# A graph layer's edge stage: VectorE's one-hots in two parts, and the low part of the window one turn later

## The chip, the cores and the metric

The kernel runs on one core of a Trainium2 chip. The metric is the time on the device in microseconds (us), the median of several runs. Engines are named as in the profile: PE is TensorE (PEld its weight loads), DVE is VectorE, ACT is ScalarE, POOL is GpSimd, SP is SyncE.

## The reference

50,000 nodes with 128 features, 50,000 edges sorted by destination. All in float32:

```python
msg_in = jnp.concatenate([h[src], h[dst], w[:, None]], axis=1)
msg = jax.nn.relu(msg_in @ W1 + b1) @ W2 + b2
agg = jax.ops.segment_max(msg, dst, num_segments=n)
deg = jax.ops.segment_sum(jnp.ones((dst.shape[0],), jnp.int32), dst, num_segments=n)
agg = jnp.where((deg > 0)[:, None], agg, jnp.zeros((), h.dtype))
upd_in = jnp.concatenate([h, agg], axis=1)
y = jax.nn.relu(upd_in @ U1 + c1) @ U2 + c2
out = layernorm(x + y)          # h is x
```

## The kernel before, in words

The 50,000 edges are cut into 98 chunks of 512. Two stages follow each other: the edge stage (about 30 to 535 us) makes the messages and their running maxima and stores them as rows in msg_rows; the node stage (about 540 us to the end) picks for each node the row where its run of edges ends, and computes the update and the layer norm. The change touches the edge stage only. (A branch called general, for other graphs, is not run.)

In the edge stage each chunk passes these steps:

- POOL gathers the 512 source rows with four indirect DMAs (gather, L287) into one of four slots of src_rows. For chunk c it waits until chunk c-4 has been transposed.
- PE transposes them into src_ps (turn_rows, L825); ACT copies that to src_hi, rounded (src_columns, L481); DVE makes the rest, src_lo = src_ps - src_hi (src_rest, L650). Values are split so, in a high and a low part, for three products in a fast format.
- Destination rows are not gathered. Since edges are sorted, a chunk's destinations lie in a window of 640 rows, loaded by SP in one piece (window, L365). ACT rounds it to window_hi (split_window, L474), DVE makes window_lo = window - window_hi (L669, 128x640). DVE also writes one-hot matrices `pick` from the places of the edges (L665): five comparisons per chunk, of 284, 228, 328, 356 and 100 columns, one for each of the window's five tiles. PE multiplies them with both window parts into hi_ps and lo_ps (pick_rows, L837), and ACT copies these to dst_hi and dst_lo (L487, L488).
- PE makes the hidden layer in hid_ps: one product for the weights' row and biases (L853), then six (layer_1, L843 to L845). ACT makes hid_hi (hidden, L494), DVE hid_lo from hid_ps and hid_hi (hidden_rest, L656). hid_ps is one bank: the next L853 waits for hid_lo.
- PE makes the messages in msg_ps (layer_2), ACT moves them with the bias to spare_ps (messages, L500), DVE runs the maximum over them in a scan (run_maximum, L680), PE transposes the maxima (turn_maxima, L871), ACT copies them to max_rows (L508) and issues their store (L513). DVE writes the node number beside them (node_column, L689, 4 columns).

Each engine runs a software pipeline written out by hand: `pipeline(engine, [(lag, step), ...])`. In turn t an engine does its steps in the order of the list, each for chunk t - lag, and waits on semaphores in front of each step. Engines execute strictly in order. The lists before the change:

```python
pipeline(pe, [(2, layer_1), (1, pick_rows), (5, turn_maxima), (3, layer_2), (0, turn_rows)])
pipeline(act, [(4, messages), (1, src_columns), (2, hidden), (0, split_window), (1, dst_columns), (5, message_rows), (6, store)])
pipeline(dve, [(4, run_maximum), (1, src_rest), (2, hidden_rest), (0, pick_columns), (5, node_column)])
pipeline(sp, [(0, load), (1, load_weights), (2, load_restarts)])
```

POOL has no list in this stage; it issues gathers one after the other. SP loads window and places (L365, L366) for a slot once s_lo says that window_lo of the chunk four before is made. `pick` and window_lo have two buffers, so DVE waits on s_picked for the chunk two before. In PE's turn, pick_rows of chunk t-1 waits on s_pick and s_lo, and turn_rows of chunk t on s_src_lo of chunk t-1.

Of the kernel before, what the change touches and what calls it, by code (L numbers as in the profile page):

```python
# [5 lines left out]
def gnn_layer(nc, x, src, dst, edge_weight, W1, b1, W2, b2, U1, c1, U2, c2, src_cols, dst_near, dst_grid, dst_cols, next_cols, w_rows_in, x_cols, out):  # L6
# [19 lines left out]
    ALU, ACT, AX = mybir.AluOpType, mybir.ActivationFunctionType, mybir.AxisListType  # L26
# [17 lines left out]
    BANDS = ((0, 0, 284), (3, 284, CH), (1, 28, 356), (2, 156, CH), (4, 412, CH))  # L44
# [21 lines left out]
    with ExitStack() as ctx:  # L66
        def sb(name, shape, dt):
            return ctx.enter_context(nc.sbuf_tensor(name, shape, dt))
# [4 lines left out]
        def sem(name):  # L73
            return ctx.enter_context(nc.semaphore(name))
# [54 lines left out]
        restart, place = sb("restart", [P, SLOTS, CH], BF16), sb("place", [P, SLOTS, CH], F16)  # L129
        window = sb("window", [P, SLOTS, 5, D], F32)  # L130
        window_hi, window_lo = sb("window_hi", [P, SLOTS, 5, D], F32R), sb("window_lo", [P, 2, 5, D], F32R)
        pick = sb("pick", [P, 2, PICKS], F32R)
        bases = sb("bases", [1, 2 * NC], I32)
        win_row_i = sb("win_row_i", [P, 5], I32)
        win_row = sb("win_row", [P, 5], F32)
# [35 lines left out]
        s_base_T, s_base, s_hi, s_lo, s_pick, s_picked = (sem(n) for n in ("s_base_T", "s_base", "s_hi", "s_lo", "s_pick", "s_picked"))  # L171
# [37 lines left out]
        def pipeline(eng, stages, tail=P):  # L209

            depth = max(lag for lag, _ in stages)
            head = SLOTS * (-(-(depth + SLOTS) // SLOTS))
            rest = head + (NC - SLOTS - head) // SLOTS * SLOTS

            def turn(t, turn_slot):  # L220
                for lag, step in stages:
                    c = t - lag
                    if isinstance(t, int) and not 0 <= c < NC:
                        continue
                    step(c, (turn_slot - lag) % SLOTS, tail if isinstance(c, int) and c == NC - 1 else P)

            for t in range(head):
                turn(t, t % SLOTS)
            with eng.Fori(head, rest - SLOTS + 1, SLOTS) as t:
                for k in range(SLOTS):  # L230
                    turn(t + k, k)
            for t in range(rest, NC + depth):
                turn(t, t % SLOTS)
# [17 lines left out]
        def later(c, lag):  # L251

            return not isinstance(c, int) or c >= lag

        def banded(bands):

            at = 0
            for tile, first, end in bands:
                yield tile, first, end, slice(at, at + end - first)
                at += end - first  # L260

        def landed(c, slot, slots, per=1):

            return ((c - slot % slots) // slots + 1) * 16 * per
# [314 lines left out]
        def _(dve):  # L579
# [26 lines left out]
            at = CH + 7 * GRID  # L606
            for n, (j, limit) in enumerate(AT_LEAST + BELOW):
                last = dve.tensor_scalar(flags[:, at + n:at + n + 1], dst_f[:, j:j + 1], dst_f[:, 0:1], float(limit), ALU.subtract,
                                         ALU.is_lt if n < len(AT_LEAST) else ALU.is_ge)
# [35 lines left out]
            def windowed():  # L645
# [13 lines left out]
                def pick_columns(c, slot, parts):  # L659
                    two = slot % 2  # L660
                    dve.wait_ge(s_place_in[slot], landed(c, slot, SLOTS))
                    if later(c, 2):
                        dve.wait_ge(s_picked, c - 1)
                    for tile, first, end, at in banded(BANDS):
                        last = dve.tensor_scalar(pick[:, two, at], place[:, slot, first:end], win_row[:, tile:tile + 1], None, ALU.is_equal)  # L665
                    last.then_inc(s_pick, 1)
                    dve.wait_ge(s_hi, c + 1)
                    flat = "p k f -> p (k f)"
                    dve.tensor_tensor(window_lo[:, two, :, :].rearrange(flat), window[:, slot, :, :].rearrange(flat),  # L669
                                      window_hi[:, two, :, :].rearrange(flat).bitcast(F32), ALU.subtract).then_inc(s_lo, 1)  # L670
# [13 lines left out]
                def node_column(c, slot, parts):  # L684
# [3 lines left out]
                        dve.wait_ge(s_beyond, 16)  # L688
                    dve.tensor_copy(max_rows[:, slot % 2, :, D], end_node[:, bass.ds(c, 1), :].rearrange("p a q -> p (a q)")).then_inc(s_column, 1)  # L689

                pipeline(dve, [(4, run_maximum), (1, src_rest), (2, hidden_rest), (0, pick_columns), (5, node_column)])


                dve.wait_ge(s_found, 16)
# [54 lines left out]
            def general():  # L749
# [52 lines left out]
                tiles(dve, update)  # L802

            choose(dve, general, windowed)

        @block.tensor
# [192 lines left out]
```

## Time and profile before

| | |
|---|---|
| median of 3 runs | 973.79 us (972.58 to 974.87) |
| the profiled execution | 974.47 us, of which the span is 972.4 us |
| mean granted TensorE clock | 0.989 of full speed |
| busy: PE, DVE, ACT, POOL | 909.7, 842.5, 769.6, 543.0 us |
| gathers on POOL (L287) | 392, 384.8 us busy |

The span runs from the first to the last instruction; the execution's own time is 2.1 us more. Busy time says little here, because each stage has its own limit: four engines share the edge stage closely. The views to read are the chain that ended last, the waits of that stage, and the timeline of a turn. In the timeline a row gives its start, its duration, the engine, the line and the tile written and read; brackets hold the idle time before it and what ended it. Consecutive instructions of DVE overlap a little at their ends (the next starts before the last has ended), so spacings between starts are what a turn adds up from.

### The profile page before, as it was taken

To read this page: it belongs to the slowest core of one execution; us is meant where nothing else is said; L and a number is where in the kernel's file an instruction comes from. 1 tells how busy PE (TensorE), PEld (TensorE's weight loads), DVE (VectorE), ACT (ScalarE), POOL (GpSimd) and SP (SyncE) were. 2 spreads that over 40 slices of the span, in tenths; PEclk is the share of its full clock that TensorE was granted. 3 is DMA by queue.
4 is the path that set the end of the run, shared out by engine and by line. 5 is a ranking of instruction groups with operands and counts; after the bars stand their busy time and mean duration, and the time that the engine had idled before them with its cause. 6 is when DMAs were issued, how large, how long until landed. Compare 5 with 4: busy or idle time off the path is not lost.

```text
span 972.4 us, 22241 instructions
## 1 busy us (share of the span) xinstructions
PE 909.7 (94%) x4808; PEld 706.0 (73%) x4808; DVE 842.5 (87%) x2707; ACT 769.6 (79%) x1570; POOL 543.0 (56%) x507
## 2 busy tenths in 40 slices
PE   0699999999999999999998599999999999999996
PEld 0588888778777887787786477777777777777774
DVE  6599999998989999999997578888888888888885
ACT  0477878777778777777776389999999999999997
POOL 7577777777777777777772233333333333333331
PEclk9999999999999999999999699999999999999999
DMA  7768887777888878887873657777777777777772
GB/s 183 185 174 236 231 228 230 218 211 222 228 219 211 232 227 229 227 214 226 225 230 110 174 157 203 209 201 206 203 209 202 203 209 204 208 197 209 204 210 94
DMA packets 216761, 199.28 MB, mean 205 GB/s; under 512 B 19233, under 2 KB 172000, under 8 KB 216730
## 3 DMA queue, kind: packets, MB, share of 16 engines
q1 hardware_dynamic: 187990, 145.23, 55.4%
q0 software_dynamic: 12624, 25.92, 11.4%
q10 hardware_dynamic: 16116, 27.81, 7.7%
q14 instruction: 22, 0.18, 0.1%
q8 instruction: 9, 0.15, 0.1%
HBM read 145.21 MB, written 53.67 MB: 205 GB/s over the span
## 4 chain that ended last, share of the span: by engine, by line
PE 52%; POOL 28%; issue 10%; DMA 6%; DVE 3%; ACT 1%; SPq 0%; DVEq 0%; ACTq 0%
POOL src_rows L287 28%; PE src_ps L904 9%; PE hid_ps L896 9%; PE lo_ps L888 7%; PE hi_ps L888 6%; DMA src_rows<-in_x_dram,src_idx 4%; PE hid_ps L843 4%; PE hid_ps L845 3%; PE hid_ps L844 3%; PE lo_ps L837 1%; PE src_ps L825 1%; PE hi_ps L837 1%; PE spare_ps L914 1%; PE msg_ps L914 1%; PE small_ps L914 1%
## 5 line engine op out<-in xcount | busy, mean ns | idle before, releaser
L287 POOL DMA_INDIRECT src_rows<-in_x_dram,src_idx x392 | 384.8, 982 | 126.7 <-issue 114.5
L314 POOL TENSOR_TENSOR window_lo<-ewindow,window_hi 128x640 fp32r<-128x640 f32 x98 | 152.6, 1557 | 283.2 <-DVE pick L715 279.6
L665 DVE TENSOR_SCALAR pick<-place,win_row 128x284 fp32r<-128x284 f16 (+4 forms) x490 | 149.0, 369 | 5.4 <-issue 5.4
L715 DVE TENSOR_SCALAR pick<-count,ewin_node 128x264 fp32r<-128x264 f16 (+4 forms) x490 | 139.5, 353 | 4.7 <-PE lo_ps L888 4.7
L680 DVE TENSOR_TENSOR_SCAN max_T<-restart,max_T,spare_ps 128x512 f32<-128x512 bf16 x97 | 123.7, 1275 | 17.9 <-ACT spare_ps L500 16.6
L888 PE MATMUL hi_ps<-pick,window_hi 128*128 128x264 f32 (+4 forms) x490 | 129.5, 286 | 8.7 <-issue 8.7
L494 ACT ACTIVATE hid_hi<-hid_ps 128x512 fp32r<-128x512 f32 x98 | 58.8, 600 | 94.2 <-PE hid_ps L845 94.2
L837 PE MATMUL hi_ps<-pick,window_hi 128*128 128x284 f32 (+4 forms) x490 | 131.2, 286 | 0.8 <-DVE window_lo L669 0.8
L837 PE MATMUL lo_ps<-pick,window_lo 128*128 128x284 f32 (+4 forms) x490 | 129.0, 299 | 0.0
L888 PE MATMUL lo_ps<-pick,window_lo 128*128 128x264 f32 (+4 forms) x490 | 128.6, 295 | 0.0
L904 PE MATMUL src_ps<-hid_T,u 128*128 128x512 f32 x196 | 106.0, 623 | 1.7 <-DVE max_T L722 1.0
L888 PEld LDWEIGHTS hi_ps<-pick,window_hi 128*128 128x128 f32 x490 | 93.0, 190 | 13.2 <-issue 8.9
L896 PE MATMUL hid_ps<-x_T,u1a 128*128 128x512 f32 x196 | 101.3, 599 | 0.0
L837 PEld LDWEIGHTS hi_ps<-pick,window_hi 128*128 128x128 f32 x490 | 93.8, 191 | 6.1 <-DVE pick L665 1.2
L837 PEld LDWEIGHTS lo_ps<-pick,window_lo 128*128 128x128 f32 x490 | 93.9, 192 | 4.4
L888 PEld LDWEIGHTS lo_ps<-pick,window_lo 128*128 128x128 f32 x490 | 93.2, 190 | 4.5
L528 ACT ACTIVATE src_hi<-hi_ps 128x512 fp32r<-128x512 f32 x98 | 58.6, 597 | 35.2 <-PE lo_ps L888 35.2
L825 PE MATMUL src_ps<-ident,src_rows 128*128 128x128 f32 x392 | 61.8, 281 | 23.7 <-issue 16.2
L656 DVE SCALAR_TENSOR_TENSOR hid_lo<-hid_ps,hid_hi 128x512 fp32r<-128x512 f32 x98 | 67.4, 688 | 17.6 <-ACT hid_hi L494 16.1
L522 ACT ACTIVATE window_hi<-ewindow 128x640 fp32r<-128x640 f32 x98 | 74.6, 761 | 9.3 <-DMA ewindow<-msg_rows 9.3
L825 PEld LDWEIGHTS src_ps<-ident,src_rows 128*128 128x128 f32 x392 | 46.3, 142 | 46.3 <-DMA src_rows<-in_x_dram,src_idx 22.6
L669 DVE TENSOR_TENSOR window_lo<-window,window_hi 128x640 fp32r<-128x640 f32 x98 | 79.8, 814 | 0.0
(139 smaller groups left out, 2152.7 us busy)
## 6 DMA issues: line engine op xcount, KB each, us to landing
ewindow<-msg_rows SPq DMA_DIRECT2D x98, 330.0 KB, 3.9
window<-in_x_dram SPq DMA_DIRECT2D x98, 320.0 KB
msg_rows<-max_rows ACTq DMA_DIRECT2D x98, 264.0 KB
x_T<-in_x_cols_dram SPq DMA_DIRECT2D x98, 256.0 KB, 3.2
out_dram<-out_rows SPq DMA_DIRECT2D x97, 256.0 KB, 3.3
place<-place_rows SPq DMA_DIRECT2D x98, 128.0 KB
restart<-restart_rows SPq DMA_DIRECT2D x98, 128.0 KB
src_rows<-in_x_dram,src_idx POOLq DMA_INDIRECT x392
```

The source lines that it names most:

```text
L287: pool.indirect_dma_start(out=src_rows[:, slot, q, :], out_offset=None, in_=x[:, :], in_offset=bass.IndirectOffsetOnAxis(ap=src_idx[:, c, ...
L314: pool.tensor_tensor(window_lo[:, slot % 2, :, :], ewindow[:, slot, :, 0:D], window_hi[:, slot, :, :].bitcast(F32), ALU.subtract).then_inc ...
L522: act.activation(window_hi[:, slot, :, :], ewindow[:, slot, :, 0:D], ACT.Copy).then_inc(s_ehi, 1)
L665: last = dve.tensor_scalar(pick[:, two, at], place[:, slot, first:end], win_row[:, tile:tile + 1], None, ALU.is_equal)
L669: dve.tensor_tensor(window_lo[:, two, :, :].rearrange(flat), window[:, slot, :, :].rearrange(flat), window_hi[:, two, :, :].rearrange(flat ...
L680: dve.tensor_tensor_scan(max_T[:, two, :], restart[:, slot, :], spare_ps[:, :], max_T[:, 1 - two, CH - 1:CH] if later(c, 1) else RESTART, ...
L715: last = dve.tensor_scalar(pick[:, two, at], count[:, first:end], ewin_node[:, two, tile:tile + 1], None, ALU.is_equal)
L825: last = pe.transpose(src_ps[:, q * P:(q + 1) * P], src_rows[:, slot, q, :], ident[:, :])
L837: last = pe.matmul(bank[:, first:end], part[:, two, tile, :], pick[:, two, at], start=(tile == 0), stop=(tile == 4))
L888: last = pe.matmul(bank[:, first:end], part[:, place_of, tile, :], pick[:, two, at], start=(tile == 0), stop=(tile == 4))
L896: pe.matmul(hid_ps[:, :], u1a[:, :], x_T[:, slot, :], start=True, stop=False)
L904: pe.matmul(src_ps[:, :], u2[:, :], hid_T[:, slot % 2, :], start=True, stop=True).then_inc(s_y_mm, 1)
```

## The change

Only DVE's program in the edge stage changes. The step pick_columns makes the first three one-hots of chunk t; a new step pick_last makes the last two and signals s_pick. The subtraction window_lo becomes a step of its own, window_rest, with lag 1, at the head of the turn. Between them stand steps that read PSUM.

```diff
-                    for tile, first, end, at in banded(BANDS):
-                        last = dve.tensor_scalar(pick[:, two, at], place[:, slot, first:end], win_row[:, tile:tile + 1], None, ALU.is_equal)
+                    for tile, first, end, at in list(banded(BANDS))[0:3]:
+                        dve.tensor_scalar(pick[:, two, at], place[:, slot, first:end], win_row[:, tile:tile + 1], None, ALU.is_equal)
+
+                def pick_last(c, slot, parts):
+                    for tile, first, end, at in list(banded(BANDS))[3:5]:
+                        last = dve.tensor_scalar(pick[:, slot % 2, at], place[:, slot, first:end], win_row[:, tile:tile + 1], None, ALU.is_equal)
                     last.then_inc(s_pick, 1)
+
+                def window_rest(c, slot, parts):
+                    two = slot % 2
                     dve.wait_ge(s_hi, c + 1)
+                    if later(c, 2):
+                        dve.wait_ge(s_picked, c - 1)
                     flat = "p k f -> p (k f)"
                     dve.tensor_tensor(window_lo[:, two, :, :].rearrange(flat), window[:, slot, :, :].rearrange(flat),
                                       window_hi[:, two, :, :].rearrange(flat).bitcast(F32), ALU.subtract).then_inc(s_lo, 1)
...
-                pipeline(dve, [(4, run_maximum), (1, src_rest), (2, hidden_rest), (0, pick_columns), (5, node_column)])
+                pipeline(dve, [(1, window_rest), (4, run_maximum), (0, pick_columns), (1, src_rest), (0, pick_last), (2, hidden_rest), (5, node_column)])
```

VectorE's instructions of one turn in the middle of the edge stage, before; the names behind "waits" are semaphores:

```order
L680 SCALAR_TENSOR_TENSOR max_T<-restart,max_T,spare_ps 128x512 [waits s_max_turned,s_max,s_restart_in0,s_msg]
L650 TENSOR_TENSOR src_lo<-src_ps,src_hi 128x512 [waits s_hid_mm,s_src_T]
L656 SCALAR_TENSOR_TENSOR hid_lo<-hid_ps,hid_hi 128x512 [waits s_msg_mm,s_hid_hi]
L665 TENSOR_SCALAR pick<-place,win_row 128x284 [waits s_picked,s_place_in0]
L665 TENSOR_SCALAR pick<-place,win_row 128x228
L665 TENSOR_SCALAR pick<-place,win_row 128x328
L665 TENSOR_SCALAR pick<-place,win_row 128x356
L665 TENSOR_SCALAR pick<-place,win_row 128x100
L669 TENSOR_TENSOR window_lo<-window,window_hi 128x640 [waits s_hi]
L689 COPY max_rows<-end_node 128x4 [waits s_rows_out1]
```

One-hots, window_lo and the node column follow each other without a PSUM operation between them.

The same place after the change, from scan to scan (the scan is L689 now, the node column L698):

```order
L689 SCALAR_TENSOR_TENSOR max_T<-restart,max_T,spare_ps 128x512 [waits s_max_turned,s_max,s_restart_in0,s_msg]
L665 TENSOR_SCALAR pick<-place,win_row 128x284 [waits s_picked,s_place_in0]
L665 TENSOR_SCALAR pick<-place,win_row 128x228
L665 TENSOR_SCALAR pick<-place,win_row 128x328
L650 TENSOR_TENSOR src_lo<-src_ps,src_hi 128x512 [waits s_hid_mm,s_src_T]
L669 TENSOR_SCALAR pick<-place,win_row 128x356
L669 TENSOR_SCALAR pick<-place,win_row 128x100
L656 SCALAR_TENSOR_TENSOR hid_lo<-hid_ps,hid_hi 128x512 [waits s_msg_mm,s_hid_hi]
L698 COPY max_rows<-end_node 128x4 [waits s_rows_out1]
L678 TENSOR_TENSOR window_lo<-window,window_hi 128x640 [waits s_picked,s_hi]
```

The one-hots moved ahead of src_lo and hid_lo, three and two; the node column and window_lo changed places, and window_lo stays the last operation before the next scan, though it belongs to the following turn's list now. The instructions of PE, ACT, POOL and SP keep their order.

## Rows read from the trace of the kernel before

**Rows 1.** The page: the chain that ended last, by line.

```profile
POOL src_rows L287 28%; PE src_ps L904 9%; PE hid_ps L896 9%; PE lo_ps L888 7%; PE hi_ps L888 6%; DMA src_rows<-in_x_dram,src_idx 4%; PE hid_ps L843 4%; PE hid_ps L845 3%; PE hid_ps L844 3%; PE lo_ps L837 1%; PE src_ps L825 1%; PE hi_ps L837 1%; PE spare_ps L914 1%; PE msg_ps L914 1%; PE small_ps L914 1%
```

**Rows 2.** Waits, 140 to 520 us: who waited for whom, us in total, times, longest.

```profile
POOL src_rows L287 <- issue: 86.2, 283, 0.3
...
PEld src_ps L825 <- DMA src_rows<-in_x_dram,src_idx: 22.6, 41, 2.0
...
DVE hid_lo L656 <- ACT hid_hi L494: 11.9, 39, 1.2
DVE max_T L680 <- ACT spare_ps L500: 11.0, 18, 1.5
```

**Rows 3.** Groups by line on POOL, 45 to 520 us: busy, mean ns | idle before, releasers.

```profile
L287 POOL DMA_INDIRECT src_rows<-in_x_dram,src_idx x368 | 361.0, 981 | 112.3 <-issue 107.3 <-PE src_ps L825 5.0
```

**Rows 4.** Tile src_rows on POOL, the same stretch: duration min/median/max in ns, first and last start.

```profile
L287 POOL DMA_INDIRECT src_rows<-in_x_dram,src_idx x368: 940/944/1597, 44.1 to 516.6; - x184
```

**Rows 5.** Timeline, the transposes of chunks 22 and 97: start us, us taken, then the instruction.

```profile
139.88 0.60 PE L825 MATMUL src_ps<-ident,src_rows 128*128 128x128 f32 x4
...
521.07 0.60 PE L825 MATMUL src_ps<-ident,src_rows 128*128 128x128 f32 x4
```

**Rows 6.** Timeline, a turn of the edge stage.

```profile
254.21 0.39 PE L853 MATMUL hid_ps<-w,w1c 12*128 12x512 bf16 x1
...
254.62 1.28 DVE L680 TENSOR_TENSOR_SCAN max_T<-restart,max_T,spare_ps 128x512 f32<-128x512 bf16 x1
...
255.82 0.67 DVE L650 TENSOR_TENSOR src_lo<-src_ps,src_hi 128x512 fp32r<-128x512 f32 x1
...
256.86 0.69 DVE L656 SCALAR_TENSOR_TENSOR hid_lo<-hid_ps,hid_hi 128x512 fp32r<-128x512 f32 x1 [0.37 <-ACT hid_hi L494]
...
257.47 1.60 DVE L665 TENSOR_SCALAR pick<-place,win_row 128x284 fp32r<-128x284 f16 x5
...
258.57 0.60 PE L825 MATMUL src_ps<-ident,src_rows 128*128 128x128 f32 x4
258.87 0.81 DVE L669 TENSOR_TENSOR window_lo<-window,window_hi 128x640 fp32r<-128x640 f32 x1
258.95 0.68 ACT L500 ACTIVATE spare_ps<-msg_ps,b_col 128x512 f32<-128x512 f32 x1
...
259.10 0.39 PE L853 MATMUL hid_ps<-w,w1c 12*128 12x512 bf16 x1
259.34 1.20 POOL L287 DMA_INDIRECT src_rows<-in_x_dram,src_idx  x1 [0.30 <-PE src_ps L825]
...
259.61 0.18 DVE L689 COPY max_rows<-end_node 128x4 f32 x1
259.70 1.27 DVE L680 TENSOR_TENSOR_SCAN max_T<-restart,max_T,spare_ps 128x512 f32<-128x512 bf16 x1
```

**Rows 7.** Timeline in narrow stretches: single one-hots, the subtraction, a gather.

```profile
252.21 0.36 DVE L665 TENSOR_SCALAR pick<-place,win_row 128x284 fp32r<-128x284 f16 x1
...
253.11 0.39 DVE L665 TENSOR_SCALAR pick<-place,win_row 128x356 fp32r<-128x356 f16 x1
...
253.60 0.81 DVE L669 TENSOR_TENSOR window_lo<-window,window_hi 128x640 fp32r<-128x640 f32 x1
...
262.09 0.94 POOL L287 DMA_INDIRECT src_rows<-in_x_dram,src_idx  x1 [0.30 <-issue]
...
262.64 0.50 DVE L665 TENSOR_SCALAR pick<-place,win_row 128x228 fp32r<-128x228 f16 x1
```

**Rows 8.** Timeline: the first, one and the last of 12 gathers of 1.58 to 1.60 us.

```profile
53.01 1.59 POOL L287 DMA_INDIRECT src_rows<-in_x_dram,src_idx  x1 [0.30 <-issue]
...
294.93 0.81 DVE L669 TENSOR_TENSOR window_lo<-window,window_hi 128x640 fp32r<-128x640 f32 x1
294.98 1.59 POOL L287 DMA_INDIRECT src_rows<-in_x_dram,src_idx  x1 [0.30 <-issue]
...
516.56 1.60 POOL L287 DMA_INDIRECT src_rows<-in_x_dram,src_idx  x1 [0.30 <-issue]
```

## The prediction, made before the changed kernel was run

> **What bounds the kernel now.** I read the page first, for the chain of work that ended last. Its largest line is the gather of source rows on POOL, L287, with 28% of the span [rows 1]; everything else in it is TensorE work in small shares. The gathers exist only in the edge stage, so that stage is where the change has to be judged; the node stage has none of the moved instructions.
>
> Next, the waits of the stage from 140 us on [rows 2]. POOL's idle time before a gather is "issue", 283 times, never over 0.3 us: POOL waits for nobody. TensorE does wait: 22.6 us before its transposes, for gathers to land. VectorE waits 11.9 us for ScalarE's hid_hi and 11.0 us for spare_ps. Nobody waits for VectorE.
>
> POOL's own pace comes from two rows. 368 gathers (92 chunks of four) have a mean of 981 ns and 112.3 us of idle in front of them, 0.305 us each [rows 3]; the median is 944 ns, the longest 1597 [rows 4]. An undisturbed chunk costs 4 x (0.944 + 0.305) = 5.00 us. TensorE's turn, from one L853 to the next, is 259.10 - 254.21 = 4.89 us [rows 6]. From chunk 22 to chunk 97 the transposes move on by 521.07 - 139.88 = 381.19 us in 75 turns, 5.08 us each [rows 5]. So POOL sets this pace, and TensorE would be the next bound, 0.19 us per turn lower: 381.19 - 75 x 4.89 = 14.4 us is all that can be won.
>
> What VectorE does to POOL is the mean above the median: 368 x (981 - 944) ns = 13.6 us. Most of it comes from one operation. The gather at 294.98 starts 0.05 us after window_lo (L669) and takes 1.59 us instead of 0.94; twelve are like it, from 53.01 to 516.56 us [rows 8]. The gather at 259.34 starts 0.47 us after window_lo and takes 1.20 [rows 6]. Both end 0.83 to 0.86 us after window_lo has ended: a gather that starts during window_lo does nothing until it is over. The loss is 0.70 - offset (0.65 at 0.05; 0.26 at 0.47, where the formula gives 0.23). The twelve cost 12 x 0.65 = 7.8 us, smaller ones the other 5.8.
>
> One-hots behave otherwise. The gather at 262.09 ends at 263.03 in its usual 0.94 us, and the one-hot of 228 columns that began at 262.64 takes 0.50 us, while one of 284 columns took 0.36 [rows 7]. Here VectorE gives way, by some 0.1 to 0.2 us.
>
> **The change part by part.** Nothing is added: the same ten VectorE instructions per turn in a new order, with one more wait, on s_picked, before window_lo; it asks for a selection TensorE finished turns before, so its price is 0.
>
> *Order and positions.* I lay the new order on the turn of [rows 6]. The scan starts at 254.62 and the next instruction 1.20 us later (255.82). The first three one-hots take 253.11 - 252.21 = 0.90 us, the last two 253.60 - 253.11 = 0.49 [rows 7]. hid_lo takes 257.47 - 256.86 = 0.61, src_lo I take at 0.60 by that row, node column 0.09 (259.61 to 259.70). So: three one-hots at 255.82, src_lo at 256.72, two one-hots at 257.32, hid_lo at 257.81, node column at 258.42, window_lo at 258.51 instead of 258.87, ended at 259.32. The next scan cannot start before spare_ps is there, 258.95 + 0.68 = 259.63, practically where it was (259.70).
>
> *src_lo later*, from 255.82 to 256.72. It must be done (+0.67 = 257.39) before the transposes at 258.57: 1.2 us of cover. Price 0.
>
> *hid_lo later*, from 256.86 to 257.81, done at 258.50. It frees hid_ps for the L853 at 259.10: 0.6 us of cover, and TensorE has its DMA waits behind that. Price 0; if cover went, at most the overrun in those turns.
>
> *The wait for hid_hi goes* (0.37 us in this turn; 11.9 us over the 75 turns, 0.16 on average [rows 2]). What is late next is spare_ps, in front of the scan: the idle time moves there. VectorE's turn of 4.7 us of work fits in 5.08. Price 0 in itself.
>
> *One-hots in two runs.* A gather's end now meets a run of 0.90 or of 0.49 us instead of 1.39. VectorE's delay of 0.1 to 0.2 us occurs as before, about once or twice per turn, and falls into slack. Price for POOL about 0: only 30 ns or so on some gathers.
>
> The Trainium skill, page "SBUF — State Buffer", section "SBUF: two separate sides", speaks otherwise: VectorE operations in a two-port mode lock GpSimd out of the ports it writes descriptors through. By it a gather's end would be held by the run of one-hots, and the sum would come out some 14 us lower (rival below); by [rows 7], where the gather is unharmed and the one-hot is held, the term is 0, and I take that.
>
> *window_lo a turn later in the program* is the only term with a price. In time it stays just ahead of the scan and is 0.16 us earlier on average, 0.81 us long as before, once per turn. The number of chances to hit a gather is the same; only the phase against POOL changes. From below: no hits at all, -13.6 us. From above: a hit of 0.65 us in each of the 95 turns, 62 - 14 = +48 us. Nearer rows: if phases were spread evenly over a gather's period of 1.25 us, the mean loss would be 0.70 x 0.70 / 2 / 1.25 = 0.20 us per turn, 95 x 0.20 = 18.6 us, which is +5.0 against today's 13.6. If the full hits alone went, it would be -7.8. I take 0, between the two.
>
> The sum: 974.5 (the profiled execution's own time, span 972.4) + 0 = 974.5. The median of the runs shown is 0.7 lower, 973.8. I state 974.0.
>
> **The rivals.** About 0.2%, 1.9 us, is what a measurement of this kernel can tell from no change.
>
> *Faster: the full hits vanish.* In the old order the last one-hot is 0.18 us long and stands directly before window_lo. If a gather's end holds it, window_lo starts some 0.3 us behind that end, just when POOL starts its next gather (0.30 us of issue): a full hit by construction, as in [rows 8]. In the new order src_lo and hid_lo stand between one-hots and window_lo, so this coupling is gone. Gain up to 7.8 us: 974.0 - 7 = 967, the floor being 974 - 14 = 960. Against it: the same coupling also puts many window_lo into harmless places, and only 12 of 95 turns show it.
>
> *Faster by the floor: runs of one-hots hold gathers.* If a gather whose end meets a run were held until the run is over, it would lose 1.39 x 1.39 / 2 / 1.25 = 0.77 us per turn before and (0.90 x 0.90 + 0.49 x 0.49) / 2 / 1.25 = 0.42 after; 0.35 x 95 = 33 us is more than the 14.4 that can be won, so the time would be 960. This is what the page's rule named above amounts to. Against it: the gather of [rows 7] and the median of 944 ns [rows 4].
>
> *Slower: window_lo settles where gathers start.* Its mechanism is the phase. POOL's chunk and TensorE's turn run locked to each other, through landing; VectorE follows TensorE. Window_lo 0.16 to 0.37 us earlier can lie in front of a gather's start where it used to lie behind one, and in a locked stage that repeats turn after turn. It decides from the point where the mean loss exceeds today's 13.6 / 95 = 0.14 us per turn. Evenly spread phases give +5.0; a hit of 0.3 us in two turns of three gives 19 us, +5.4; in every turn 28.5, +15. I price it at 974 + 7 = 981, up to 989. The node column's 0.09 us directly before window_lo speaks for it: held by a gather's end, it puts window_lo right before the next gather start, 0.3 us on.
>
> *Without effect:* the collisions depend on POOL and TensorE alone, and VectorE's new phase is absorbed: 974.
>
> **How the numbers follow.** Hits exchanged (my forecast, its own range 971 to 979): 0.40, of which 0.10 end faster, 0.18 within 0.2%, 0.12 slower. Full hits vanish 0.20. Floor 0.04. Slower rival 0.28. Without effect 0.08. Together faster 0.34, same 0.26, slower 0.40. The range must reach into the faster and the slower rival, which hold 0.48 together: I take 966 to 983, which leaves out the floor at 960 and the case of a hit in every turn.
>
> **What would show it.** Right: gathers' mean near 981 ns over 45 to 520 us; window_lo never hit itself; VectorE's wait for hid_hi near 0 and its wait for spare_ps near 23 us; the turn of TensorE still 4.89 us where it doesn't wait; the node stage as long as before. The first faster rival: far fewer gathers of 1.59 us, mean under 965 ns. The slower one: mean above 1000 ns, gathers of 1.1 to 1.5 us in most turns. Wrong altogether: TensorE waiting for src_lo, hid_lo or window_lo, or a time outside the range with the gathers' mean unchanged.

## The result, and the profile after

The changed kernel takes 980.78 us (median of 10 runs, 976.86 to 983.76), the kernel before 973.16 us beside it (10 runs, 968.69 to 976.31): a ratio of 1.0077, with a 95% interval of 1.0056 to 1.0097. It is slower by 7.6 us, 0.8%. The profiled execution took 980.76 us, its span is 978.6 us.

The page's chain by line, which answers to [rows 1]:

```profile
POOL src_rows L287 19%; PE src_ps L913 9%; PE hid_ps L905 9%; PE lo_ps L897 7%; PE hi_ps L897 6%; PE hid_ps L852 5%; PE hid_ps L853 4%; PE hid_ps L854 4%; DMA msg_rows<-max_rows 4%; PE lo_ps L846 2%; PE hi_ps L846 2%; DMA src_rows<-in_x_dram,src_idx 2%; PE src_ps L834 1%; PE row_ps L880 1%; PE hid_ps L862 1%
```

POOL's gathers have fallen from 28% of the span to 19%, though they delay more than before: the chain follows POOL only until it meets a wait that something else ended last. New in it are the stores to msg_rows with 4%, yet from 140 to 520 us ScalarE waits for such a store only once, 0.9 us. A falling share in this view is no gain. The waits from 140 to 520 us (us in total, times, longest), beside [rows 2]:

```profile
POOL src_rows L287 <- issue: 87.2, 286, 0.3
...
DVE max_T L689 <- ACT spare_ps L500: 26.7, 43, 1.8
PEld src_ps L834 <- DMA src_rows<-in_x_dram,src_idx: 20.4, 27, 2.5
...
PEld hid_ps L862 <- DVE hid_lo L656: 7.4, 25, 0.6
DVE hid_lo L656 <- ACT hid_hi L494: 4.5, 3, 2.0
PE hid_ps L862 <- DVE hid_lo L656: 1.8, 7, 0.4
```

POOL still waits for nobody. VectorE's wait for hid_hi has fallen from 11.9 to 4.5 us and that for spare_ps has risen from 11.0 to 26.7. New are the two rows of hid_ps: TensorE waits for hid_lo before L862, in 25 turns and 7.4 us. The seven waits in PE's row fall into the same time as seven of PEld's, so the sum of both rows, 7.4 + 1.8 = 9.2 us, which the expectations and the table below use, counts them twice. Of each wait 0.17 us stands before this load in other turns too; by that estimate hid_lo costs TensorE 7.4 - 25 x 0.17 = 3.2 us. I had given it 0.6 us of cover.

POOL's group by line from 45 to 520 us (busy, mean ns, idle before), beside [rows 3]:

```profile
L287 POOL DMA_INDIRECT src_rows<-in_x_dram,src_idx x363 | 363.6, 1002 | 110.6 <-issue 108.8 <-PE src_ps L834 1.8
```

And min/median/max of its durations from 45 to 525 us, beside [rows 4]:

```profile
L287 POOL DMA_INDIRECT src_rows<-in_x_dram,src_idx x367: 940/944/1408, 44.6 to 523.9; - x184
```

The median is unchanged at 944 ns, the mean has gone from 981 to 1001 ns: 367 x (1001 - 944) = 20.9 us lost, against 13.6 before. The difference, 7.3 us, is about the whole loss in time (7.6 us between the medians, 6.3 us between the two profiled executions). Sorted by what VectorE was doing when the gather started, 16.2 us are lost beside window_lo, against 11.4 before, and 4.9 us beside one-hots, against 2.1. The longest gather is 1408 ns instead of 1597: in this execution the full hits are gone, as the faster rival said (a second one, e8, has five of 1.50 to 1.56 us), and the sum is worse all the same. Sixty-five gathers take 1.12 to 1.41 us now, 17 of them for a reason of their own (below); before there were 13 of 1.12 to 1.26 and 12 of 1.58 to 1.60 in this stretch.

The transposes of chunks 22 and 97, beside [rows 5]:

```profile
140.71 0.60 PE L834 MATMUL src_ps<-ident,src_rows 128*128 128x128 f32 x4
...
528.69 0.60 PE L834 MATMUL src_ps<-ident,src_rows 128*128 128x128 f32 x4
```

387.98 us in 75 turns, 5.17 each instead of 5.08. The last transposes are 7.6 us later than before, while the two profiled executions differ by 980.76 - 974.47 = 6.3 us: the whole loss arises in the edge stage, and what follows it is 1.3 us shorter here.

The timeline shows how small losses become so many. Fifteen rows out of four turns (start us, us taken, engine, line); it corresponds to [rows 6] and [rows 8]:

```profile
425.25 0.81 DVE L678 TENSOR_TENSOR window_lo<-window,window_hi 128x640 fp32r<-128x640 f32 x1
...
426.21 0.95 POOL L287 DMA_INDIRECT src_rows<-in_x_dram,src_idx  x1 [0.30 <-issue]
...
428.66 0.58 DVE L669 TENSOR_SCALAR pick<-place,win_row 128x356 fp32r<-128x356 f16 x2
428.71 1.15 POOL L287 DMA_INDIRECT src_rows<-in_x_dram,src_idx  x1 [0.30 <-issue]
...
429.82 0.82 DVE L678 TENSOR_TENSOR window_lo<-window,window_hi 128x640 fp32r<-128x640 f32 x1
...
430.17 1.28 POOL L287 DMA_INDIRECT src_rows<-in_x_dram,src_idx  x1 [0.30 <-issue]
...
434.81 0.38 DVE L698 COPY max_rows<-end_node 128x4 f32 x1
434.88 0.81 DVE L678 TENSOR_TENSOR window_lo<-window,window_hi 128x640 fp32r<-128x640 f32 x1
...
435.32 0.66 ACT L500 ACTIVATE spare_ps<-msg_ps,b_col 128x512 f32<-128x512 f32 x1
435.49 1.02 POOL L287 DMA_INDIRECT src_rows<-in_x_dram,src_idx  x1 [0.30 <-issue]
...
436.33 1.28 DVE L689 TENSOR_TENSOR_SCAN max_T<-restart,max_T,spare_ps 128x512 f32<-128x512 bf16 x1 [0.65 <-ACT spare_ps L500]
...
439.48 0.68 DVE L656 SCALAR_TENSOR_TENSOR hid_lo<-hid_ps,hid_hi 128x512 fp32r<-128x512 f32 x1
...
440.14 0.81 DVE L678 TENSOR_TENSOR window_lo<-window,window_hi 128x640 fp32r<-128x640 f32 x1
...
440.21 0.39 PE L862 MATMUL hid_ps<-w,w1c 12*128 12x512 bf16 x1
...
440.56 1.21 POOL L287 DMA_INDIRECT src_rows<-in_x_dram,src_idx  x1 [0.30 <-issue]
```

The first window_lo (425.25) meets no gather: one starts 0.96 us behind it. The second (429.82) holds the gather of 430.17, 0.35 us behind it, for 0.34 us; the third (434.88) the one of 435.49, 0.61 behind, for 0.07; the fourth (440.14) the one of 440.56, 0.42 behind, for 0.27. Then it begins again. Three of these distances, 0.97, 0.35 and 0.42, come again to 0.02 us in 10 of 18 such rounds of four turns; the other, of the window_lo in front of the first turn of the loop's body, lies between 0.24 and 0.72 us in those rounds. Phases don't spread evenly over a gather's period, they lock. They did so before the change too, in better places: there the next gather started 0.7 us or more behind window_lo, out of its reach, in 69 of 94 turns (45 to 525 us), and now it does in 29 of 94.

Two more things stand in these rows. The gather of 428.71 takes 1.15 us although no window_lo is near: it starts 0.05 us behind the fourth one-hot (428.66). Seventeen gathers are like it. And the scan of 436.33 starts 0.35 us after its input, spare_ps, is there (435.32 + 0.66 = 435.98). That is the first turn of the loop's body, which holds four turns; it happens 20 times in either kernel (0.36 us here, mostly 0.38 in the kernel before). Everything behind it on VectorE is late by so much: hid_lo ends at 440.16, and L862, which in the turns before came 4.88 us behind its predecessor, waits for it until 440.21. Of the 9.2 us in the two rows of waits, 7.5 stand in the turn behind the first of the body, as here.

### The profile page after: what moved, and what is told of

Same layout as the page of the kernel before. It is cut to its first block, busy times and chain, and to the rows that moved or that the text cites. A ratio compares the mean times of both kernels' runs of the same rounds, so it can differ in the third digit from the quotient of the medians.

```text
span 978.6 us, 22317 instructions
## 1 busy us (share of the span) xinstructions
PE 910.4 (93%) x4808; PEld 707.2 (72%) x4808; DVE 842.7 (86%) x2707; ACT 766.6 (78%) x1570; POOL 551.2 (56%) x507
## 4 chain that ended last, share of the span: by engine, by line
PE 59%; POOL 19%; issue 9%; DMA 6%; DVE 5%; ACT 2%; ACTq 1%; DVEq 0%; SPq 0%
POOL src_rows L287 19%; PE src_ps L913 9%; PE hid_ps L905 9%; PE lo_ps L897 7%; PE hi_ps L897 6%; PE hid_ps L852 5%; PE hid_ps L853 4%; PE hid_ps L854 4%; DMA msg_rows<-max_rows 4%; PE lo_ps L846 2%; PE hi_ps L846 2%; DMA src_rows<-in_x_dram,src_idx 2%; PE src_ps L834 1%; PE row_ps L880 1%; PE hid_ps L862 1%
## 5 line engine op out<-in xcount | busy, mean ns | idle before, releaser
L287 POOL DMA_INDIRECT src_rows<-in_x_dram,src_idx x392 | 392.9, 1002 | 125.4 <-issue 117.6
L689 DVE TENSOR_TENSOR_SCAN max_T<-restart,max_T,spare_ps 128x512 f32<-128x512 bf16 x97 | 123.9, 1277 | 34.7 <-ACT spare_ps L500 34.3
L665 DVE TENSOR_SCALAR pick<-place,win_row 128x284 fp32r<-128x284 f16 (+2 forms) x294 | 96.6, 383 | 5.4 <-issue 5.3
L834 PE MATMUL src_ps<-ident,src_rows 128*128 128x128 f32 x392 | 61.4, 280 | 26.8 <-issue 16.2
L852 PE MATMUL hid_ps<-src_hi,u1b_hi 128*128 128x512 f32 x98 | 77.6, 792 | 0.0
```

The costliest lines, as they stand in the source:

```text
L287: pool.indirect_dma_start(out=src_rows[:, slot, q, :], out_offset=None, in_=x[:, :], in_offset=bass.IndirectOffsetOnAxis(ap=src_idx[:, c, ...
L689: dve.tensor_tensor_scan(max_T[:, two, :], restart[:, slot, :], spare_ps[:, :], max_T[:, 1 - two, CH - 1:CH] if later(c, 1) else RESTART, ...
L834: last = pe.transpose(src_ps[:, q * P:(q + 1) * P], src_rows[:, slot, q, :], ident[:, :])
L852: pe.matmul(bank, hi[:, :], in_hi, start=start, stop=False)
```

## The experiments

Two theories. A: the time is POOL's, and the change is slower because window_lo, at its new places, holds more gathers. B: hid_lo comes too late for TensorE, and this is what costs the time. Each diff is against the changed kernel unless it says otherwise. Ratios are to the kernel before, run beside it.

### e1 and e2: each half of the change alone

e1 keeps five one-hots together and moves only window_lo, which amounts to exchanging it with the node column:

```diff
-pipeline(dve, [(1, window_rest), (4, run_maximum), (0, pick_columns), (1, src_rest), (0, pick_last), (2, hidden_rest), (5, node_column)])
+pipeline(dve, [(1, window_rest), (4, run_maximum), (1, src_rest), (2, hidden_rest), (0, pick_columns), (5, node_column)])
```

> Five one-hots together again, window_lo alone as the last operation of the turn behind the node column. Theory A (window_lo holds more gathers, because of where it stands against POOL's pace): the order of before but for node column and window_lo exchanged, so the phase is nearly that of before: 973 +- 3 us, mean of the gathers from 45 to 520 us 975 to 990 ns, against 981 before and 1001 with the change. Theory B (hid_lo comes too late for TensorE's next L853): hid_lo stands early here, so no wait of TensorE for it, and 973 us as well. Both fail if it is at 980: then the exchange with the node column is the cause.

Measured: 972.34 us, ratio 0.9973 (0.9954 to 0.9992). POOL's group by line:

```profile
L287 POOL DMA_INDIRECT src_rows<-in_x_dram,src_idx x368 | 359.4, 977 | 112.2 <-issue 110.6 <-PE src_ps L830 1.5
```

e2 keeps the one-hots in two parts and puts window_lo back into its turn, in front of the node column:

```diff
-pipeline(dve, [(1, window_rest), (4, run_maximum), (0, pick_columns), (1, src_rest), (0, pick_last), (2, hidden_rest), (5, node_column)])
+pipeline(dve, [(4, run_maximum), (0, pick_columns), (1, src_rest), (0, pick_last), (2, hidden_rest), (0, window_rest), (5, node_column)])
```

> One-hots in two parts as in the change, window_lo in its old turn, before the node column. Theory A: window_lo starts 0.1 us earlier than in the change, the coupling to the one-hots is that of the change: 978 to 983 us, gathers' mean 995 to 1010 ns. Theory B: hid_lo stands where it does in the change, TensorE waits 7 to 11 us for it: 979 to 982 us. Both fail at 973.

Measured: 977.24 us, ratio 1.0013 (0.9991 to 1.0035); its profiled execution took 978.37 us. POOL's group by line:

```profile
L287 POOL DMA_INDIRECT src_rows<-in_x_dram,src_idx x366 | 363.0, 992 | 111.6 <-issue 110.0 <-PE src_ps L834 1.5
```

TensorE's waits for hid_lo, 140 to 520 us:

```profile
PEld hid_ps L862 <- DVE hid_lo L656: 6.1, 16, 0.7
...
PE hid_ps L862 <- DVE hid_lo L656: 2.2, 6, 0.5
```

So the later window_lo alone costs nothing; it wins 0.1 to 0.5%. The division of the one-hots alone raises the gathers' mean to 992 ns, with 61 gathers of 1.12 to 1.3 us and one of 1.54. Its ratio does not stand clear of no change, though both theories had 978 or more, and it lies below that of the change (1.0056 to 1.0097). Neither half alone brings the loss; the two together do. The gathers show it in parts: beside window_lo they lose 11.4 us in the kernel before, 8.5 in e1, 11.7 in e2 and 16.2 with the change; beside one-hots 2.1, 3.4, 6.2 and 4.9.

Theory B's waiting is there nearly whole in e2 (6.1 of 7.4 us in PEld's row) and costs little or nothing. For the slower rival I had said that the node column in front of window_lo would bring it about. Small hits come without it (e2), and by itself the exchange costs nothing (e1); with divided one-hots the loss beside window_lo is 4.5 us larger with the exchange than without it (16.2 against 11.7). The path that I had given is not the usual one, though: window_lo starts 0.07 us behind the node column even where this one is held, as at 434.81. What the path is stays open.

### e3, e4 and e9: window_lo without its second input in SBUF

The subtrahend is a bank of PSUM that holds zeros. e3 is the changed kernel with this edit, e4 the kernel before, e9 the order of e5 below. All three leave the low part of the window out of the computation.

```diff
-dve.tensor_tensor(window_lo[:, two, :, :].rearrange(flat), window[:, slot, :, :].rearrange(flat),
-                  window_hi[:, two, :, :].rearrange(flat).bitcast(F32), ALU.subtract).then_inc(s_lo, 1)
+dve.tensor_tensor(window_lo[:, two, :, :], window[:, slot, :, :],
+                  small_ps[:, 0:D].unsqueeze(1).to_broadcast([P, 5, D]), ALU.subtract).then_inc(s_lo, 1)
```

> The changed kernel, but window_lo subtracts a bank of PSUM that holds zeros instead of window_hi: it has one input in SBUF only and takes about as long. The low part of the window is left out of the computation by this. Theory A: no gather is held by window_lo, those of over 1.1 us are some 20 beside the fourth one-hot at most, the mean is 945 to 957 ns, and POOL's end moves up by 17 us; the time is 981 - 14 = 964 to 969 us, where TensorE is the bound. Theory B: hid_lo is as late as before, so the time stays within 3 us of 981.

Measured: 967.35 us, ratio 0.9916 (0.9888 to 0.9945). POOL's group by line, then the durations on src_rows:

```profile
L287 POOL DMA_INDIRECT src_rows<-in_x_dram,src_idx x366 | 348.1, 951 | 111.6 <-issue 111.6
```

```profile
L287 POOL DMA_INDIRECT src_rows<-in_x_dram,src_idx x366: 940/944/1158, 45.3 to 505.0; - x183
```

TensorE's waits for hid_lo, 140 to 520 us:

```profile
PEld hid_ps L863 <- DVE hid_lo L657: 12.0, 30, 0.7
...
PE hid_ps L863 <- DVE hid_lo L657: 5.5, 16, 0.5
```

> The same in the kernel before (the low part of the window is left out). Theory A: mean of the gathers 944 to 948 ns, time 973 - 12 = 959 to 963 us. Theory B says nothing of gathers: 973 +- 2 us. The difference to the changed kernel with the same edit is what theory A does not explain: 0 to 3 us by theory A, 7.6 by theory B.

Measured: 963.29 us, ratio 0.9874 (0.9834 to 0.9914). POOL's group by line:

```profile
L287 POOL DMA_INDIRECT src_rows<-in_x_dram,src_idx x367 | 349.3, 952 | 111.9 <-issue 108.5 <-PE src_ps L826 3.4
```

In both runs the edit moves window_lo's second input and leaves its duration as it was (0.81 us). Ten gathers of e4 start 0.04 to 0.05 us behind window_lo, as the twelve full hits of the kernel before did; they take 0.94 to 0.96 us instead of 1.58 to 1.60. One of them:

```profile
352.50 0.81 DVE L670 TENSOR_TENSOR window_lo<-window,small_ps 128x640 fp32r<-128x640 f32 x1
352.54 0.94 POOL L287 DMA_INDIRECT src_rows<-in_x_dram,src_idx  x1 [0.30 <-issue]
```

This decides between the theories. In e3 VectorE works in the order of the change, and TensorE waits for hid_lo even longer (12.0 us in PEld's row, 17.5 in both rows); yet the time falls by 13 us, because no gather is held by window_lo any more. Theory A said 964 to 969, theory B 981. (In e4 mean and time lie just above theory A's ranges: gathers still lose 2.8 us beside one-hots.) It also shows the second input in SBUF to be the cause: with it in PSUM, window_lo and a gather run side by side. The Trainium skill, page "SBUF — State Buffer", section "Who interferes with whom", states such a rule: a VectorE instruction with two SBUF inputs contends with a GpSimd instruction that reads SBUF. The runs agree with it for these gathers, which read their indices from SBUF: 1597 ns at most in the kernel before, 1158 in e3. The same section infers, however, that `tensor_tensor` leaves the writing of descriptors alone; here a gather that starts during one is held all the same.

Once window_lo holds no gather, the changed order is still some 4 us behind the old one (967.35 us, no run under 965.46, against 963.29, none over 963.96; the intervals of the ratios overlap). e9 asks whether that is hid_lo.

> The order of e5 (hid_lo earlier) with the edit of e3 (window_lo with one input in SBUF; the low part of the window is left out). e3 left the changed kernel 4 us behind the kernel before with the same edit (967.4 against 963.3), with TensorE waiting 17.5 us for hid_lo. If that wait is the rest of the cost once POOL is out of the way, it is gone here (under 3 us) and the time is 962 to 965 us. If the 4 us have another cause, such as the one-hots beside gathers, 966 to 968 us.

Measured: 964.38 us (963.47 to 965.75), ratio 0.9893 (0.9860 to 0.9926), where e3 had 965.46 to 969.59 us. POOL's group by line, then TensorE's waits for hid_lo:

```profile
L287 POOL DMA_INDIRECT src_rows<-in_x_dram,src_idx x366 | 348.9, 953 | 111.6 <-issue 108.0 <-PE src_ps L835 3.7
```

```profile
PEld hid_ps L863 <- DVE hid_lo L657: 3.0, 13, 0.4
...
PE hid_ps L863 <- DVE hid_lo L657: 0.4, 2, 0.2
```

The waits are gone but for 3 us and the time is back within the expected range, with the gathers as in e3. The intervals of the two ratios overlap, so this is likely rather than shown: theory B's effect exists, is worth some 3 us, and appears only where TensorE is the bound.

### e5: hid_lo earlier, one-hots still in two parts

```diff
-pipeline(dve, [(1, window_rest), (4, run_maximum), (0, pick_columns), (1, src_rest), (0, pick_last), (2, hidden_rest), (5, node_column)])
+pipeline(dve, [(1, window_rest), (4, run_maximum), (1, src_rest), (0, pick_columns), (2, hidden_rest), (0, pick_last), (5, node_column)])
```

> The changed kernel with two steps moved: src_lo before the first three one-hots, hid_lo before the last two. One-hots stay in two parts, window_lo stays last before the scan. Theory B's cause is taken away (hid_lo 0.5 us earlier): TensorE's wait for hid_lo before L862 falls from 9.2 us (140 to 520 us) to under 2. Theory A: the time follows the gathers' mean: at a mean of 980 ns 973 us, at 1000 ns 980 us; which of the two it is depends on the new phase, and I expect 985 to 995 ns and 974 to 979 us. Theory B: 973 +- 1.5 us whatever the gathers' mean is.

Measured: 973.05 us, ratio 0.9991 (0.9978 to 1.0005). POOL's group by line, then TensorE's waits for hid_lo:

```profile
L287 POOL DMA_INDIRECT src_rows<-in_x_dram,src_idx x366 | 356.8, 975 | 111.6 <-issue 109.1 <-PE src_ps L834 2.4
```

```profile
PEld hid_ps L862 <- DVE hid_lo L656: 1.4, 5, 0.6
...
PE hid_ps L862 <- DVE hid_lo L656: 0.5, 2, 0.3
```

The time is that of the kernel before. Both causes are smaller at once here (mean 975 ns, waits 1.9 us in both rows), so this run alone can't part them; theory B's forecast of 973 came true, theory A's forecasts of the mean and of the time were 10 ns and 1 us too high. With e2 (waits of 8.3 us in both rows, ratio 1.0013) and e3 it fits A. It shows in any case that cutting the one-hots in two is not slow in itself: where the parts stand is.

### e6, e7 and e10: window_lo in parts

If a gather is held only by the operation that it meets, a shorter operation holds it less. e6 makes two operations of 320 columns with two one-hots between them:

```diff
+def window_half(c, slot, k):
+    ...
+    at = slice(320 * k, 320 * k + 320)
+    return dve.tensor_tensor(window_lo[:, two, :, :].rearrange(flat)[:, at], window[:, slot, :, :].rearrange(flat)[:, at],
+                             window_hi[:, two, :, :].rearrange(flat)[:, at].bitcast(F32), ALU.subtract)
...
+pipeline(dve, [(4, run_maximum), (1, src_rest), (0, pick_columns), (2, hidden_rest), (0, window_first), (0, pick_last), (0, window_second), (5, node_column)])
```

> window_lo in two halves of 320 columns (0.42 us each by the 0.814 us for 640), with the last two one-hots between them; hid_lo stands before the first half. Theory A: what a gather can lose is the rest of a half, at most 0.3 us, on average over even phases 2 x 0.32 x 0.32 / 2 / 1.25 = 0.08 us per turn, 8 us in 95 turns against 13 before: mean of the gathers 960 to 972 ns, 966 to 972 us. Theory B (hid_lo is what matters): as before, 973 us. If a gather that was held by the first half is held again by the second, the mean is above 981 ns and the time above 974.

Measured: 967.46 us (965.67 to 971.29), ratio 0.9938 (0.9917 to 0.9959). POOL's group by line, then min/median/max of window_lo's operations on VectorE:

```profile
L287 POOL DMA_INDIRECT src_rows<-in_x_dram,src_idx x367 | 355.6, 969 | 111.9 <-issue 110.3 <-PE src_ps L841 1.5
```

```profile
L676 DVE TENSOR_TENSOR window_lo<-window,window_hi x190: 473/479/518, 46.4 to 516.6; 128x320 fp32r<-128x320 f32 x190
```

This beats both kernels: 5.9 us below the kernel before, beside it. The gathers' mean is where theory A had it, although a half takes 0.48 us and not the 0.42 I had derived. The order of the other steps differs from that of the kernel before too, and no run has this order with window_lo in one piece.

e7, against the kernel before, puts the two halves directly behind each other:

```diff
-pipeline(dve, [(4, run_maximum), (1, src_rest), (2, hidden_rest), (0, pick_columns), (5, node_column)])
+pipeline(dve, [(4, run_maximum), (1, src_rest), (2, hidden_rest), (0, pick_columns), (0, window_first), (0, window_second), (5, node_column)])
```

> The kernel before, with window_lo in two halves directly behind each other. Measures whether POOL gets in between two such operations. If it does: no gather over 1.35 us, mean under 975 ns, 967 to 973 us. If a held gather waits until both are over: gathers of 1.6 us as before, mean 980 to 990 ns, 973 to 977 us.

Measured: 972.54 us, ratio 0.9996 (0.9977 to 1.0014). POOL's group by line, then its durations:

```profile
L287 POOL DMA_INDIRECT src_rows<-in_x_dram,src_idx x368 | 357.5, 972 | 112.2 <-issue 110.0 <-PE src_ps L837 2.1
```

```profile
L287 POOL DMA_INDIRECT src_rows<-in_x_dram,src_idx x368: 940/945/1305, 43.8 to 513.5; - x184
```

No gather takes over 1305 ns: POOL gets in between two such operations, even where they follow without a gap. The full hits are gone and the mean fell to 972 ns; the time did not follow beyond the noise. So e6's lead of 5 us over e7 is more than the gathers' means explain (3 ns x 368 = 1.1 us); what gives the rest is open.

e10 goes one step further, with three parts of 224, 208 and 208 columns and one one-hot between each:

```diff
-    at = slice(320 * k, 320 * k + 320)
+    at = slice((0, 224, 432)[k], (224, 432, 640)[k])
...
+pipeline(dve, [(4, run_maximum), (1, src_rest), (0, pick_columns), (2, hidden_rest), (0, window_first), (0, pick_fourth), (0, window_second), (0, pick_last), (0, window_third), (5, node_column)])
```

> As e6, with window_lo in three parts (224, 208, 208 columns) and the fourth and fifth one-hot between them. A third can hold a gather for at most 0.2 us: mean over even phases 3 x 0.2 x 0.2 / 2 / 1.25 = 0.05 us per turn, 4.6 us in all; mean of the gathers 952 to 964 ns. VectorE's turn grows by 0.06 us to 4.83 us against TensorE's 4.89. If POOL's loss decides: 963 to 967 us. If VectorE's turn has become the bound: waits of TensorE for hid_lo or window_lo over 8 us and 968 us or more.

Measured: 974.63 us, ratio 0.9995 (0.9979 to 1.0012): a miss. POOL's group by line, and one of its gathers in the timeline:

```profile
L287 POOL DMA_INDIRECT src_rows<-in_x_dram,src_idx x367 | 360.6, 983 | 111.9 <-issue 110.4 <-PE src_ps L848 1.5
```

```profile
175.45 0.36 DVE L680 TENSOR_TENSOR window_lo<-window,window_hi 128x208 fp32r<-128x208 f32 x1
175.47 1.16 POOL L287 DMA_INDIRECT src_rows<-in_x_dram,src_idx  x1 [0.30 <-issue]
```

TensorE's waits for hid_lo are small (3.8 us from 140 to 520), so VectorE has not become the bound. The mean is 983 ns where I had 952 to 964. The gather starts 0.02 us behind the beginning of a third, the worst place, and loses 0.21 us; of 48 gathers of 1.12 to 1.2 us, 44 start so, within 0.08 us of a third's beginning, and four behind the fourth one-hot. Even phases were assumed again, and again they lock. A shorter operation takes less from each gather that it meets, but more gathers are met: in e6 28 lose 6.7 us to the halves, here 65 lose 9.8 us to the thirds.

### e8: the changed kernel once more

> The changed kernel once more, on the same chip as the three others: ratio to before 1.006 to 1.010, gathers' mean 995 to 1006 ns, TensorE's wait for hid_lo 7 to 11 us. All theories agree on it; it shows how far two executions of it differ.

Measured: 980.67 us, ratio 1.0055 (1.0033 to 1.0077), just under what was expected and as slow as the first time. POOL's group by line of its profiled execution, which took 984.27 us:

```profile
L287 POOL DMA_INDIRECT src_rows<-in_x_dram,src_idx x362 | 363.9, 1005 | 110.3 <-issue 108.8 <-PE src_ps L834 1.5
```

All profiled executions of full kernels, in order of the gathers' mean; the waits are PEld's and PE's rows added, and e2's execution is one of its slowest (972.40 to 978.44):

| kernel | mean of the gathers, ns | profiled execution, us | TensorE's wait for hid_lo, us |
|---|---|---|---|
| e6 halves | 969 | 968.44 | 2.1 |
| e7 halves adjacent | 972 | 971.36 | 0.2 |
| e5 hid_lo first | 975 | 969.98 | 1.9 |
| e1 late only | 977 | 973.91 | 0.2 |
| before | 981 | 974.47 | 0 |
| e10 thirds | 983 | 974.63 | 3.8 |
| e2 split only | 992 | 978.37 | 8.3 |
| after | 1001 | 980.76 | 9.2 |
| e8 after again | 1005 | 984.27 | 8.8 |

From 969 to 1005 ns, 36 ns x 368 gathers = 13.2 us; the times differ by 15.8. The time follows the mean to some 2 us and not closer: e5 is faster than e7, and of two executions of one and the same kernel (after, e8) the one with the higher mean is longer, but by 3.5 us for 1.5 us of gathers. Part of what looks like noise may be how the phases fell.

## Why the prediction was right in its range and wrong in its likeliest case

**What bounds the kernel**: right. POOL waits for nobody before and after, and the price of window_lo's collisions is what changed; e4 takes them away and gives 11 us back, e3 gives 13 against the changed kernel; 14.4 us was said to be the most that the old order could win. One size was off: I gave window_lo all of the 13.6 us, and 2.1 of them stand beside one-hots.

**Order and positions**: right in the main. window_lo ran just ahead of the scan; the wait for hid_hi moved to spare_ps (26.7 us, 23 were forecast), though 4.5 us of it stayed where near 0 was forecast.

**window_lo's price of 0, "between the two"**: the term that was mis-sized. Gathers lose 4.8 us more beside it (16.2 against 11.4), of 7.3 us in all; the rest is the one-hots' (next paragraph). I had set the extremes off against each other: -7.8 if the full hits go, +5.0 if phases spread evenly. Both happened at once in part: the full hits went, and hits of 0.31 us on average came in 48 of 94 turns. The result is that of the slower rival (981, chance 0.28), and its condition was met: 0.14 us of loss per turn was the point, and 16.2 / 94 = 0.17 was reached by window_lo alone. Its signs came too: a mean above 1000 ns, and 65 gathers of 1.12 to 1.41 us. So did a sign that I had put under "wrong altogether", TensorE waiting for hid_lo. That its 981 us came out to the microsecond is partly luck, since it gave all of its 7 us to window_lo. The node column, which I held to speak for it, takes part, but only together with divided one-hots (e1, e2) and not by the path I gave. Repetition in a locked stage, which I named too, is what the timeline shows. How the lock comes about is not settled: distances repeat every four turns, the length of the loop's body, and the gather beside the fourth one-hot is part of the round, but no run separates these.

**One-hots in two runs, price about 0**: too low. From one gather [rows 7] I had read that one-hots give way to gathers. That holds for a gather already under way, and only late in it: one-hots of 328 columns that start 0.5 to 0.6 us into a gather take 0.58 us instead of 0.38 (median of 17 in the kernel before), and those that start in its first 0.4 us are not delayed. A gather that starts right behind a one-hot's start is held by some 0.2 us; 17 such in the changed kernel, 3.6 us, none before. The rival at the floor (960), for which runs of one-hots hold gathers' ends, fell: ends are not held, and with the run divided more gathers started right behind a one-hot, not fewer.

**hid_lo later, 0.6 us of cover**: wrong. TensorE waited in 25 turns, 7.4 us. The turn I laid the order on was not the first of the loop's body; there the scan comes 0.36 us later, with held one-hots on top, and the cover is used up. The price in time was still near 0, since TensorE waited behind POOL anyway (e2), and likely about 3 us where it didn't (e3 against e9).

**Without effect and full hits vanish**: the one fell, the other came true in its mechanism (none over 1.41 us, and five over it in e8, against twelve) and not in its sum. In the kernel before all twelve full hits stand as it said: window_lo starts 0.26 us behind the end of a gather, the next gather 0.04 us behind window_lo.

## What to carry to other kernels

Where GpSimd's gathers set the pace, read their mean against their median, and look in the timeline at what VectorE does when the long ones start. Here an operation with two inputs in SBUF held a gather that would start during it until it had ended, and with one of them in PSUM it did not; these runs left out a part of the result, so what a full kernel gains by it is not measured. Cutting the operation won only once (two halves with one-hots between them, in a new order: 967.5 us against 973.4); two halves side by side and three parts won nothing. Two changes of order that are harmless alone can cost time together. Don't reckon such collisions with evenly spread phases: here two engines that follow each other locked to a pattern, and an order has to be measured. For a cover, look at the slowest turn of the loop, not at an ordinary one.

## What was not expected of the hardware

A gather's length shows what it met: 0.94 us alone, 1.15 where it begins right behind a one-hot, up to 1.60 right behind the beginning of window_lo, and in between by what is left of that. Two gathers of the changed kernel that start 0.01 and 0.03 us behind window_lo are not held; there window_lo takes 0.86 and 0.88 us instead of 0.81. Two operations that follow each other without a gap still let a waiting gather in (e7). In the first turn of each pass of the loop the scan starts 0.36 to 0.40 us after its input from ScalarE is there, 20 times in both kernels, against 0.03 us where it waits in other turns.
